# Layer 1 attention: the subtraction of the maxima moved from GpSimd to VectorE

**Profiler page.** How to read it: one execution, slowest core, us unless ns; L and a number is a source line. 1 busy time by engine, 2 the same in 40 slices (tenths; PEclk the granted TensorE clock), 3 DMA queues, 4 the chain that set the end, 5 groups by cost and what they waited for, 6 DMA issues and landing times. The chain is left out here.

```text
span 2151.7 us, 49246 instructions
## 1 busy us (share of the span) xinstructions
PE 1768.7 (82%) x14415; PEld 1521.4 (71%) x14415; DVE 1135.8 (53%) x3675; ACT 876.8 (41%) x1800; POOL 812.0 (38%) x872
## 2 busy tenths in 40 slices
PE   5888249999999999999995868887554189999990
PEld 3655249999999999999993535656444167777770
DVE  3787726665565665666665846665656312222224
ACT  2655125444445444445443645554111033333330
POOL 7888731111111111111112323332577634544541
PEclk9989669999999999999997988999555589999995
DMA  5333221121212121212214532221010055544547
GB/s 133 103 107 106 65 78 50 51 56 49 58 48 59 50 58 49 60 48 54 53 33 153 217 146 80 85 85 32 32 40 16 10 162 156 138 129 129 147 132 240
DMA packets 224846, 188.23 MB, mean 87 GB/s; under 512 B 28256, under 2 KB 194189, under 8 KB 222706
## 3 DMA queue, kind: packets, MB, share of 16 engines
q1 hardware_dynamic: 194784, 145.06, 23.7%
q0 software_dynamic: 21248, 32.04, 4.8%
q10 hardware_dynamic: 8594, 8.40, 1.2%
HBM read 110.51 MB, written 85.24 MB: 91 GB/s over the span
## 5 line engine op out<-in xcount | busy, mean ns | idle before, releaser
L1048 POOL DMA_INDIRECT YT<-e_y_t,e_place x152 | 148.5, 977 | 696.8 <-DVE e_y_t L1175 680.1
L1065 PE MATMUL ps<-e_xT,e_w1s 128*128 128x128 f32 x2432 | 322.2, 276 | 0.4 <-ACT e_xT L1124 0.4
L1071 PE MATMUL ps<-e_xT,e_w3s 128*128 128x128 f32 x2432 | 321.7, 275 | 0.0
L1087 PE MATMUL ps<-w,e_g_t 128*128 x2432 | 321.3, 275 | 0.0
L1117 ACT ACTIVATE e_gate_t<-ps 128x512 f32<-128x512 f32 x304 | 181.5, 597 | 284.6 <-PE ps L1065 284.6
L1065 PEld LDWEIGHTS ps<-e_xT,e_w1s 128*128 128x128 f32 x2432 | 296.8, 192 | 0.6 <-ACT e_xT L1124 0.6
L1071 PEld LDWEIGHTS ps<-e_xT,e_w3s 128*128 128x128 f32 x2432 | 296.6, 192 | 0.0
L1087 PEld LDWEIGHTS ps<-w,e_g_t 128*128 128x128 f32 x2432 | 295.7, 192 | 0.2 <-issue 0.2
L1161 DVE TENSOR_TENSOR e_g_t<-e_gate_t,ps 128x512 f32<-128x512 f32 x304 | 209.2, 688 | 104.2 <-PE ps L1071 101.6
L2133 POOL DMA_INDIRECT YT<-i_y_t,i_place x192 | 182.9, 953 | 208.2 <-DVE i_y_t L2181 166.6
L2155 ACT ACTIVATE i_h_t<-ps,i_b_t 128x320 f32<-128x320 f32 x256 | 132.2, 527 | 239.1 <-PE ps L2195 238.2
(11 more groups left out here) (270 smaller groups left out, 2612.6 us busy)
## 6 DMA issues: line engine op xcount, KB each, us to landing
i_w<-in_L_ffn_W SPq DMA_DIRECT2D x128, 256.0 KB
f_bd<-BD SPq DMA_DIRECT2D x128, 128.0 KB, 2.6
BD<-d_pos SPq DMA_DIRECT2D x15, 1024.0 KB, 3.8
XS<-filler SPq DMA_DIRECT2D x38, 325.0 KB, 4.2
w<-in_L_ffn_W SPq DMA_DIRECT2D x48, 256.0 KB, 3.4
e_x<-XS SPq DMA_DIRECT2D x152, 70.0 KB
YT<-filler SPq DMA_DIRECT2D x38, 256.0 KB, 4.0
i_x<-XS SPq DMA_DIRECT2D x64, 130.0 KB
```

What stands on the lines that cost most here:

```text
L1048: nc.gpsimd.indirect_dma_start(out=YT0, out_offset=bass.IndirectOffsetOnAxis(ap=place[:, n % RING:n % RING + 1], axis=0), in_=y[:, n % RIN ...
L1065: last = nc.tensor.matmul(p1[p][:, bass.ts(c, P)], w1s[:, p, bass.ts(c, P)], xT[:, m % 2, :], start=True, stop=True)
L1071: last = nc.tensor.matmul(p3[p][:, bass.ts(c, P)], w3s[:, p, bass.ts(c, P)], xT[:, m % 2, :], start=True, stop=True)
L1087: last = nc.tensor.matmul(py[p][:, 0:D], g[:, p, c, :], w2[:, bass.ds(e, 1), c, :].rearrange("p o d -> p (o d)"), start=(c == 0), stop=(c ...
```

**Timings so far.**

| what | before |
| --- | --- |
| median of 3 runs | 2165.69 us (2161.7 to 2169.46) |
| the profiled execution, its time and its span | 2153.52 us, 2151.7 us |
| attention of layer 1, rounds in the window 1290 to 1470 us | 56 in 180 us |
| in that window: PE, DVE, ACT, POOL busy | 155.17, 121.99, 98.20, 58.40 us |
| in that window: granted TensorE clock | 0.92 |
| one subtraction on GpSimd (L1530), 64 of them | 1041 to 1047 ns |
| score addition on VectorE (L1604), 64 of them | 678 to 693 ns |
| maxima on VectorE (L1612), 64 of them | 685 to 687 ns |

**Computes.**

```python
AC = jnp.einsum('ibnd,jbnd->ijbn', q_h + r_w_bias, k_h)
BD = _rel_shift(jnp.einsum('ibnd,jnd->ijbn', q_h + r_r_bias, r_k))
attn_score = (AC + BD) * scale
attn_prob = jax.nn.softmax(attn_score, axis=1)          # subtracts the maximum over j
attn_vec = jnp.einsum('ijbn,jbnd->ibnd', attn_prob, v_h)
```

**Modification.** The loop that subtracts the maxima leaves GpSimd's program. VectorE does the same operation on the same tiles as the last step of its round, for the scores whose maxima it took in that round; the semaphore that ScalarE waits for is now raised by VectorE.

```diff
--- before.py
+++ after.py
@@ -1524,11 +1524,6 @@
                                     pattern=[[DH, HEADS]], channel_multiplier=-1)
             nc.gpsimd.affine_select(out=halfmask[:], in_=halfmask[:], compare_op=ALU.is_ge, fill=0.0, base=TILES - 1,
                                     pattern=[[TILES, 2]], channel_multiplier=-1).then_inc(s["f_const"], 1)
-            for n in range(COUNT):
-                r = n % 3
-                pool.wait_ge(s["f_mx"], done(n))
-                nc.gpsimd.tensor_tensor(S[:, r], S[:, r], bc(mx[:, r, :], 2, [P, HEADS, TILES]),
-                                        ALU.subtract).then_inc(s["f_sub"], 1)
 
         @blk.scalar
         def _(act):
@@ -1611,6 +1606,13 @@
                 reuse(dve, s["f_sub"], n, 3)
                 nc.vector.tensor_reduce(mx[:, n % 3, :], S[:, n % 3], AX.X, ALU.max).then_inc(s["f_mx"], 1)
 
+            def lowered(n):
+
+                r = n % 3
+                dve.wait_ge(s["f_mx"], done(n))
+                nc.vector.tensor_tensor(S[:, r], S[:, r], bc(mx[:, r, :], 2, [P, HEADS, TILES]),
+                                        ALU.subtract).then_inc(s["f_sub"], 1)
+
             def values(n):
 
                 dve.wait_ge(s["f_pV"], done(n))
@@ -1647,6 +1649,8 @@
                     maxima(n + 2)
                 if 0 <= n + 1 < COUNT:
                     values(n + 1)
+                if 0 <= n + 2 < COUNT:
+                    lowered(n + 2)
 
         @blk.tensor
         def _(pe):
```

**Estimate beforehand.** The prediction took VectorE to fill the attention rounds, with TensorE almost as full. Longer rounds 21 us, plus 2 us in projection rounds, minus 5 us given back, made 18 us slower: 2184 us, between 2170 and 2198.

**After the run.** New time over old: 1.0048, so close to no change.

The kernel became slower, by about half of what was forecast: 2169.53 us as the median of 20 runs (2167.45 to 2173.49), against 2160.7 us before, also of 20 runs (2149.81 to 2169.46). The ratio is 1.0048, with a 95% interval of 1.0035 to 1.0061. The runs of the kernel before spread over 20 us, those of the kernel after over 6 us; that difference belongs to the answer. In two later series of 19 runs each, the kernel before had medians of 2154.13 and 2161.26 us, so a distance of medians is known to a few microseconds only.

The account below looks back on a forecast made before the run.

Parts of the forecast that it names:

- VectorE's longer rounds: Layer 1's attention, rounds without a projection: a sixth VectorE operation adds 0.65 us in each of 32 rounds, 21 us.
- the rounds with a projection: Rounds projecting queries or keys: subtraction behind VectorE's wait for TensorE delays following steps, 0.1 to 0.2 us a pair, 2 us.
- 5 us given back: Shorter maximum-to-exponential way, mostly ahead of the query round, plus stretches where TensorE's slower clock left VectorE room: minus 5 us.
- the key round had slack: In the round projecting keys, the next step has slack for the pushed denominators and scores; no separate size given.
- up to 0.4 had been expected: Query round: the queries' projection starts up to 0.4 us sooner after the scores, part of the 5 us.
- The rival: Query rounds: if GpSimd waits lead, time falls up to 14.5 us less a few, about 2157 us; no separate chance.

**Why the forecast was too high.**

The forecast was 2184 us, 18 us slower, from 21 us for VectorE's longer rounds, 2 us for the rounds with a projection and 5 us given back; measured were 8.8 us between the medians, and 2169.53 us lies just under the range of 2170 to 2198. In short: VectorE's longer rounds cost 17.4 us, the rounds with a projection 2.2 us net, and some 11 us of this came back because TensorE's clock fell less often.

**The main cause, which held.** The kernel is slower because VectorE, which fills the two rounds in four that have no projection of queries or keys, got a sixth operation there. The subtraction, 681 ns there, lengthened them from 2.10 and 2.21 us to 2.70 each. That is 1.09 us a group of four rounds, 17.4 us in 16 groups, where 21 were forecast: I gave both rounds 0.65 us, and the first took 0.60, the second 0.49, as it had a small gap before.

**The rounds with a projection: a sum that was right by luck.** The forecast gave them 2 us, as the added operation would push the next scores a little, the keys' projection would start some 0.1 us later, and the key round had slack. The query round shortened from 4.40 to 3.95 us and the key round grew from 3.36 to 3.95, in sum 0.14 us a group and 2.2 us in all. But its parts were large. The keys' projection started 0.60 us later after the score addition, behind the read-out and so behind the exponential, whose scores VectorE now finishes only after the values: in the key round it started 0.33 us ahead of the score addition, before the change 0.94. That lengthened the key round. In the query round the way from the masking of the values to the next score addition grew by 0.23 us. Together that is some 0.8 us a group, 13 us in 16. Against it the queries' projection started 0.68 us sooner after the scores, where up to 0.4 had been expected, worth 10.9 us. With the subtraction moved ahead of the values, so that the exponential isn't late, the key round was 3.36 us again and the query round 3.39.

**The step that failed: "5 us given back", for the shorter way to the exponential and for stretches where TensorE's slower clock had left VectorE room.** The shorter way alone gave back the 10.9 us just named. The clock gave back some 11 to 12 us more. Two kernels show it in which spare matmuls fill TensorE's waits ahead of the projections, so that its clock hardly falls in this stage: one is the kernel before, the other the kernel after. They lie 21.15 us apart, while the two real ones lie 8.8 us apart by their medians, and about 10 by the ratio of 1.0048. The kernel before loses time to a granted clock that falls from 1.00 to 0.50 for some three microseconds, within about a microsecond of the end of TensorE's wait for ScalarE's read-out ahead of the queries' projection; a group with such a fall took 13.2 to 13.6 us in place of 12.07. It did so 8 times in the profiled execution and 12 times when the same kernel was run again, the kernel after twice. In 13 groups the time beyond the undisturbed length was 10.8 us before, 17.6 in the repetition, and 3.1 after. The forecast took its rounds from a stretch at full clock and read the 0.92 of the stage as a mild slowness that would stay; in truth it was a row of losses that the change mostly removed. The sign was that 56 rounds in 180 us are 12.86 us a group, while the four rounds read came to 12.07: 0.79 us of each group were outside the model, 12.6 us in 16 groups.

**That the falls of the clock come with TensorE's wait, and what they cost, is shown** by filling the wait alone: with two spare sets of matmuls there the kernel before took 2145.89 us, against 2161.26 without them in the same series, ratio 0.9949. Its groups kept their 12.07 us, and the clock did not fall before the last projection of queries. The kernel after, filled, stayed at 2167.04 us. The Trainium skill, page "TensorE: Matmul & The Clock Gate", section "What's actually happening", says that the gate on TensorE's clock is set by how busy the engine has been; the filled kernels agree, with a clock of 1.00 between 1300 and 1435 us against 0.89 to 0.96 in the kernel before.

**What stays open** is why the falls are fewer after the change. TensorE then waits longer ahead of the queries, 1.74 us against 1.38, and was busy for less of the stage, 142.05 us against 155.17 of 180, so neither the length of the wait nor the average of the stage tells it. Kernels with groups of 13.30 us had 2 falls, with and without the values' matmuls doubled; those of 12.07 and 12.40 us had 7 to 12. But the length of the group doesn't settle it either: with the subtraction on GpSimd and an idle one added on VectorE, groups took 13.73 us, and the clock fell 8 times, six times for about 10 us, although TensorE was busy in them (8.97 of the 9 us from 1408 to 1417 us, at 0.50). In the kernel before, falls in a row lie about 13.7 us apart, about the length of a group that has one, while after the change a group with a fall took 14.25 or 14.51 us. So a fall may put the next wait where the clock falls again, in the kernel before and not in the one after. That is argued, not shown.

**The rival**, that the shorter way to the exponential would let the kernel gain up to 14.5 us, had its effect in the query round alone, 0.45 us a group, and lost it in the key round, 0.59; the added operation found no room in the rounds without a projection.

**What to carry to other kernels.**

Compare the rounds read in a timeline with the stage's length divided by its rounds; what is left over is a cost of its own, and a change of rhythm can move it by more than the work it moves. An average granted clock between 0.5 and 1.0 is a mixture of two levels: find where it falls and what the engine was waiting for. Check the parts of a sum and not only the sum: here 13 us of delay and 10.9 us of gain in the rounds with a projection passed for the 2 us forecast. A short wait of TensorE that is costlier than its length can be filled with repeated matmuls into a buffer that is free at that moment, where nothing reads it before it is written again, and such a pair of filled kernels also measures a change without most of the clock's noise.

**What the runs showed of the hardware.**

- In the kernel before the granted clock fell to 0.50 for some three microseconds at a TensorE wait of 1.38 us, at 8 and at 12 of the 14 such waits in two executions. With sixteen small matmuls in that wait, 0.69 us, it did so at none up to the last projection.
- With an idle subtraction added on VectorE the granted clock stood at 0.50 from 1408 to 1417 us, while TensorE was busy for 8.97 of these 9 us.
- The spread of the kernel before between executions, 20 us, went down to 4 us with that filling. Two profiles of it, 10.4 us apart, differ by 6.9 us in 13 groups of the stage, with 8 and 12 falls.
- VectorE's subtraction from two SBUF tiles took 0.68 us beside an idle GpSimd and 1.42 us beside a subtracting one, while the score addition, one input of which is in PSUM, never took over 0.693 us in the kernel before.
